# One order of three PSUM banks for all projections, sums of pairs by accumulated transposes, and a norm without the power operation

**Trace summary.** How to read it: one execution, slowest core, us unless ns; L and a number is a source line. 1 busy time by engine, 2 the same in 40 slices (tenths; PEclk the granted TensorE clock), 3 DMA queues, 4 the chain that set the end, 5 groups by cost and what they waited for, 6 DMA issues and landing times.

```text
span 4611.7 us, 69720 instructions
## 1 busy us (share of the span) xinstructions
PE 4180.6 (91%) x21206; PEld 1753.7 (38%) x21206; DVE 3761.7 (82%) x5673; ACT 3241.5 (70%) x5340; POOL 3919.5 (85%) x5162
## 2 busy tenths in 40 slices
PE   3578889999999999999999999999999999998887
PEld 1233334443434343444344444444443434333232
DVE  1278889898989888988888888989898989888662
ACT  1355667777777777777777777777777777767665
POOL 1268889998999999998999989989999989999773
PEclk9789899999999999999999999999999999999898
DMA  2466666666666666665666666666666666655320
GB/s 70 93 136 158 153 143 148 149 148 143 144 150 148 148 143 150 150 148 136 151 147 149 145 142 143 144 149 150 147 140 154 146 146 144 149 129 119 83 62 5
DMA packets 255528, 623.05 MB, mean 135 GB/s; under 512 B 105268, under 2 KB 170676, under 8 KB 255028
## 3 DMA queue, kind: packets, MB, share of 16 engines
q1 hardware_dynamic: 255156, 618.60, 58.5%
HBM read 540.85 MB, written 77.65 MB: 134 GB/s over the span
## 4 chain that ended last, share of the span: by engine, by line
PE 60%; DVE 11%; POOL 10%; issue 8%; ACT 7%; DMA 3%; DVEq 0%; SPq 0%; POOLq 0%; ACTq 0%
PE ps L678 16%; PE ps L742 9%; PE ps L813 6%; PE ps L691 5%; POOL hc L1176 4%; DVE hs L1022 3%; PE ps L802 3%; DVE ps L1007 3%; PE ps L719 3%; ACT hg L893 2%; PE ps L726 2%; DVE acc L1044 2%; PE ps L698 2%; PE ps L684 2%; PE ps L736 1%
## 5 line engine op out<-in xcount | busy, mean ns | idle before, releaser
L1176 POOL TENSOR_TENSOR hc<-hs,cb 128x448 f32<-128x448 f32 x1792 | 2032.6, 1141 | 145.7 <-PE ps L691 83.1
L1022 DVE TENSOR_TENSOR_SCAN hs<-dtb,state,ps 128x448 f32<-128x448 f32 x1536 | 1752.7, 1141 | 53.4 <-POOL state L1181 1.7
L1007 DVE TENSOR_TENSOR ps<-ps,bb 128x448 f32<-128x448 f32 x1792 | 1089.2, 613 | 425.7 <-PE ps L678 424.7
L851 ACT ACTIVATE dtb<-dtb,decay 128x448 f32<-128x448 f32 x1792 | 1097.1, 660 | 89.7 <-DMA dtb<-dt_scratch 87.4
L678 PE MATMUL ps<-dux,pick 128*128 128x448 bf16 x3584 | 1025.3, 367 | 46.4 <-DVE hs L1022 40.8
L893 ACT ACTIVATE hg<-ps,be 128x448 f32<-128x448 f32 x896 | 520.1, 631 | 324.4 <-PE ps L742 314.0
L678 PE MATMUL ps<-duz,pick 128*128 128x448 bf16 x1792 | 636.4, 355 | 0.0
L678 PEld LDWEIGHTS ps<-dux,pick 128*128 128x128 bf16 x3584 | 268.2, 99 | 791.8 <-issue 410.8
L742 PE MATMUL ps<-xn,we 64*128 64x448 f32 x1792 | 551.3, 599 | 16.8 <-ACT hg L893 16.5
L882 ACT ACTIVATE rz<-ps,bnb 128x448 f32<-128x448 f32 x448 | 281.4, 628 | 244.8 <-PE ps L726 244.6
L691 PE MATMUL ps<-hc,gather 128*32 128x448 f32 x3584 | 437.1, 559 | 16.3 <-POOL hc L1176 16.2
(11 more groups left out here) (174 smaller groups left out, 6108.0 us busy)
## 6 DMA issues: line engine op xcount, KB each, us to landing
dtb<-dt_scratch SPq DMA_DIRECT2D x448, 896.0 KB, 6.7
slab<-h_scratch SPq DMA_DIRECT2D x168, 290.0 KB, 8.2
dt_scratch<-sp SPq DMA_DIRECT2D x112, 224.0 KB, 2.0
h_scratch<-h2p SPq DMA_DIRECT2D x168, 112.0 KB
h<-h_scratch SPq DMA_DIRECT2D x56, 336.0 KB, 4.3
h_scratch<-h1s SPq DMA_DIRECT2D x56, 232.0 KB, 2.4
xw<-xn_scratch SPq DMA_DIRECT2D x112, 112.8 KB, 6.1
xw<-xn_scratch SPq DMA_DIRECT2D x112, 112.5 KB, 5.9
```

The costliest lines, as they stand in the source:

```text
L851: A.activation(a, a, ACT.Exp, scale=decay[k % 2][:, i:i + 1]).then_inc(a_ok, 1)
L1007: V.tensor_tensor(bank, bank, bb[:, k % 2, :], ALU.mult).then_inc(bu_ok, 1)
L1022: V.tensor_tensor_scan(rev(hs[:, n % RH, :], d), rev(dtb[i // 4][:, i % 4, :], d), rev(bank, d), state[:, d, i:i + 1] if k % STEPS >= 2 el ...
L1176: P_.tensor_tensor(hc[:, n % 8, :], hs[:, n % RH, :], cb[:, k % 2, :], ALU.mult).then_inc(hc_ok, 1)
```

**Old kernel.**

| | before |
|---|---|
| median of three runs (lowest to highest) | 4603.74 us (4599.36 to 4609.74) |
| profiled execution, its own time / its span | 4613.55 us / 4611.7 us |
| mean granted TensorE clock, share of full | 0.97 |
| TensorE busy | 4180.6 us (91%) |
| VectorE busy | 3761.7 us (82%) |
| ScalarE busy | 3241.5 us (70%) |
| GpSimd busy | 3919.5 us (85%) |
| chain that ended last, shares | TensorE 60%, VectorE 11%, GpSimd 10%, issue 8%, ScalarE 7%, DMA 3% |

**Computes.**

```python
x = relu(sum_p path_p(x) + x)        # 1x1, 3x3, 1x1; batch norm and relu after each
t = x.reshape(8, 3136, 64)
t0 = ln(t)                           # (v - m) / sqrt(var + 1e-5)
xn = ln(t0) * gamma + beta           # the norm inside the attention block
t = t + mamba_f(xn) + flip(mamba_b(flip(xn))) + t0
xt = ln(t)
p, idx = top_k(softmax(xt @ Wr + br), 2); w = p / p.sum()
xe = ln(xt) * ln_g[e] + ln_b[e]
y[e] = gelu(xe @ W1[e] + b1[e]) @ W2[e] + b2[e]
out = t + xt + sum(w[k] * y[idx[k]] for k in (0, 1))
```

**Change tried.** The two lists of TensorE jobs become one, sorted by slot, over three banks taken in turn; a job waits until the job three places before it has been read, by ScalarE or VectorE. The four weighted pair outputs are kept in four buffers, and 16 transposes sum them in PSUM. The norm's root is exp(-0.5 ln(v)) on ScalarE, squared there, then one Newton step of two operations on VectorE. The combination of the routing weights has one GpSimd operation less. All slot tables are changed.

```diff
-WEIGH_AT = (2, 1, 1, 1, 1, 1, 1, 1, 1, 1, 2, 2, 2, 2, 2, 2, 2, 1, 1, ... 1, 2)
-PICK_AT = (1, 0, 0, 0, 1, 0, 0, 0, 0, 0, 1, 1, 1, 1, 1, 1, 1, 0, 0, ... 0, 0)
+WEIGH_AT = (1, 1, 1, 2, 1, 2, 2, 2, 1, 1, 2, 2, 2, 2, 2, 2, 2, 2, 2, 2, 1, ... 2, 2)
+PICK_AT = (0, 1, 0, 1, 1, 1, 1, 1, 1, 1, 1, 1, 1, 1, 1, 1, 1, 1, 1, 1, 0, ... 1, 1)
...
-STEP_AT = {... 'x': -20, 'silu_u': -20, 'dt': -19, 'soft_in': -17, 'bb': -12, 'copy_bb': -10, 'cc': -9, 'copy_cc': -9, 'z': -5, ...}
+STEP_AT = {... 'x': -21, 'silu_u': -21, 'dt': -18, 'soft_in': -17, 'bb': -14, 'copy_bb': -3, 'cc': -10, 'copy_cc': -6, 'z': -5, ...}
-PAIR_AT = (4, 6, 12, 14)
-THIRD_AT = (0, 0, 1, 1, 2, 3, 5, 6, 6, 7, 7, 9, 10, 11, 12, 12)
-FOLD_AT = (6, 7, 8, 10, 10, 13, 13, 13, 14)
+PAIR_AT = (3, 6, 10, 13)
+THIRD_AT = (0, 0, 1, 1, 2, 2, 4, 5, 6, 8, 8, 9, 9, 9, 10, 12)
+FOLD_AT = (6, 7, 7, 8, 9, 11, 11, 13, 13)
-E_AT = {'mean': -2, 'square': 1, 'var': 4, 'power': 4, 'normed': 4, 'tokens_T': 9, 'logits': 10, 'compare': 8, 'places': 11, ... 'parts': 26, 'fold': 48, 'out': 62}
+E_AT = {'mean': -9, 'square': 0, 'var': 0, 'power': 0, 'root': 3, 'refine': 4, 'normed': 3, 'tokens_T': 8, 'logits': 9, 'compare': 8, 'places': 10, ... 'parts': 25, 'fold': 44, 'out': 51}
...
-        YB, MB, AB, RB = 3, 4, 5, (6, 7)
+        YB, AB, RB = 3, 4, (5, 6, 7)
...
+        for what, rank in (("x", 1), ("dt", 2), ("bb", 1), ("cc", 1), ("z", 1)):
+            RING += [(DS * k + STEP_AT[what], rank, what, k, "act") for k in range(LAST)]
+        for what, rank, by in (("tokens_T", 1, "act"), ("logits", 3, "dve"), ("fold", 1, "dve")):
+            RING += [(slots["E", what, of], rank, what, of, by) for of in of_stage["E", what]]
...
-                    if q >= 2:
-                        pe.wait_ge(r_act if RING[q - 2][4] == "act" else r_dve, ring_done[q - 2])
-                    out = ps[RB[q % 2]]
+                    if q >= 3:
+                        pe.wait_ge(r_act if RING[q - 3][4] == "act" else r_dve, ring_done[q - 3])
+                    out = ps[RB[q % 3]]
...
+                    elif what == "fold":
+                        after(ye_dve, upto("E", "down", (of, PAIRS - 1)))
+                        for i in range(PAIRS):
+                            for j in range(KT):
+                                last = MM(out[0:TT, j * 128:(j + 1) * 128], yw[:, i, j * TT:(j + 1) * TT],
+                                          ident[:, :], is_transpose=True, start=(i == 0 and j == 0),
+                                          stop=(i == PAIRS - 1 and j == KT - 1), skip_group_check=True)
...
+                def root(q, r, summed, count, ready):
+                    act.wait_ge(summed, count)
+                    A.activation(r[:, 0], q[:, 0].rearrange("p a k -> p (a k)"), ACT.Ln).then_inc(act_ch, 1)
...
+                    A.activation(r[:, 1], r[:, 0], ACT.Exp, scale=-0.5).then_inc(act_ch, 1)
...
+                    A.activation(r[:, 2], r[:, 1], ACT.Square).then_inc(ready, 1)
...
+                def refine(q, r, ready, count, inverse):
+                    dve.wait_ge(ready, count)
+                    link(V.scalar_tensor_tensor(r[:, 2], q[:, 0].rearrange("p a k -> p (a k)"), -0.5, r[:, 2],
+                                                ALU.mult, ALU.mult))
+                    V.scalar_tensor_tensor(q[:, 1].rearrange("p a k -> p (a k)"), r[:, 2], 1.5, r[:, 1],
+                                           ALU.add, ALU.mult).then_inc(inverse, 1)
...
                 def pair_out(it, i):
...
-                    if i:
-                        after(ye_sum, adds((it, 1) if i == 3 else (back(it), 4 - i)))
-                    out = yw[:, side(it), :] if i == 0 else yw[:, 2 + i % 2, :]
-                    V.scalar_tensor_tensor(out, ps[AB][:, 0:CH], be2[:, i:i + 1], wb[:, i, :], ALU.add, ALU.mult)\
+                    after(r_ps, made("fold", back(it)))
+                    V.scalar_tensor_tensor(yw[:, i, :], ps[AB][:, 0:CH], be2[:, i:i + 1], wb[:, i, :], ALU.add, ALU.mult)\
...
                 def power(st, q, known, count, summed):
...
-                    link(P_.tensor_tensor(q[:, 1].rearrange("p a k -> p (a k)"),
-                                          q[:, 0].rearrange("p a k -> p (a k)"),
-                                          half_pow[0:TT, 0:2 * KT], ALU.pow))
...
-                def add_pair(it, i):
...
-                    P_.tensor_tensor(yw[:, side(it), :], yw[:, side(it), :], yw[:, 2 + i % 2, :], ALU.add)\
-                        .then_inc(ye_sum, 1)
```

More of the change, by code:

```diff
@@ L54 @@
 E_ORD = {"mid": (3, 4, 6, 0, 1, 5, 2), "late": (3, 4, 6, 0, 1, 5, 2), "last": (3, 4, 2, 5, 1, 6, 0)}
-CONV = {"mid": [32 * q - 152 for q in range(NCH)], "first": [-188, -174, -158, -143, -1, 14, 30]}
-ROWS_IN = {"mid": [-186, -178, -167, -145, -113, -78, -50], "first": [-227, -227, -222, -220, -218, -215, -214]}
-TOKENS = {"mid": [32 * q + 160 for q in range(NCH)], "late": [32 * q + 160 for q in range(NCH)], "last": [144, 160, 176, 190, 206, 219, 234]}
+CONV = {"mid": [32 * q - 152 for q in range(NCH)], "first": [-191, -172, -157, -138, -2, 14, 31]}
@@ L58 @@
+ROWS_IN = {"mid": [-187, -178, -167, -154, -116, -88, -52], "first": [-232, -225, -224, -220, -220, -212, -212]}
+TOKENS = {"mid": [32 * q + 160 for q in range(NCH)], "late": [32 * q + 160 for q in range(NCH)], "last": [145, 160, 177, 191, 210, 228, 245]}
 LAST = NB * STEPS
 END = NB * G
-STEP_AT = {'fetch_xw': -28, 'x': -20, 'silu_u': -20, 'dt': -19, 'soft_in': -17, 'bb': -12, 'copy_bb': -10, 'cc': -9, 'copy_cc': -9, 'z': -5, 'soft_le': -18, 'soft_ym': -16, 'soft_log': -14, 'soft_dt': -14, 'part0': -10, 'part1': -9, 'part2': -7, 'put_dt': -8, 'spread0': -5, 'spread1': -3, 'spread2': 1, 'spread3': 1, 'skip': 8, 'gather0': 9, 'gather1': 13, 'gather2': 15, 'gather3': 19, 'gate': 18, 'out_proj': 20, 'add_out': 21}
+STEP_AT = {'fetch_xw': -25, 'x': -21, 'silu_u': -21, 'dt': -18, 'soft_in': -17, 'bb': -14, 'copy_bb': -3, 'cc': -10, 'copy_cc': -6, 'z': -5, 'soft_le': -17, 'soft_ym': -16, 'soft_log': -16, 'soft_dt': -16, 'part0': -11, 'part1': -10, 'part2': -5, 'put_dt': -8, 'spread0': -3, 'spread1': -2, 'spread2': 0, 'spread3': 0, 'skip': 7, 'gather0': 9, 'gather1': 13, 'gather2': 13, 'gather3': 17, 'gate': 17, 'out_proj': 20, 'add_out': 20}
@@ L70 @@
-E_LAST = {'mean': 1, 'square': 2, 'var': 2, 'power': 5, 'normed': 5, 'tokens_T': 9, 'logits': 10, 'compare': 9, 'places': 13, 'lead': 12, 'ask': 15, 'weigh': 17, 'share': 21, 'weights': 20, 'weight_parts': 20, 'parts': 25, 'fold': 48, 'out': 52}
+PAIR_AT = (3, 6, 10, 13)
+THIRD_AT = (0, 0, 1, 1, 2, 2, 4, 5, 6, 8, 8, 9, 9, 9, 10, 12)
+FOLD_AT = (6, 7, 7, 8, 9, 11, 11, 13, 13)
+A_AT = {'cut': -11, 'second': -11, 'put0': -9, 'rem1': -12, 'split1': -8, 'put1': -8, 'rem2': -9, 'split2': -6, 'put2': -5, 'arrange': 1, 'x_in': 16, 'paths': 16, 'mean': 16, 'square': 19, 'var': 17, 'power': 18, 'root': 22, 'refine': 21, 'scaled': 20, 'normed': 22, 'norm_T': 25, 'keep_xn': 24}
@@ new lines @@
+F_AT = {'fetch': -1, 'x_T': 3, 'paths_in': 6, 'rows': 10}
+A_FIRST = {'cut': -24, 'second': -19, 'put0': -13, 'rem1': -19, 'split1': -15, 'put1': -11, 'rem2': -10, 'split2': -7, 'put2': -2, 'arrange': -1, 'x_in': 15, 'paths': 16, 'mean': 19, 'square': 22, 'var': 20, 'power': 18, 'root': 22, 'refine': 23, 'scaled': 29, 'normed': 29, 'norm_T': 34, 'keep_xn': 34}
+E_AT = {'mean': -9, 'square': 0, 'var': 0, 'power': 0, 'root': 3, 'refine': 4, 'normed': 3, 'tokens_T': 8, 'logits': 9, 'compare': 8, 'places': 10, 'lead': 10, 'ask': 11, 'weigh': 15, 'share': 16, 'weights': 18, 'weight_parts': 18, 'parts': 25, 'fold': 44, 'out': 51}
@@ L71 @@
+E_LAST = {'mean': 0, 'square': 2, 'var': 3, 'power': 3, 'root': 6, 'refine': 7, 'normed': 7, 'tokens_T': 10, 'logits': 12, 'compare': 11, 'places': 13, 'lead': 14, 'ask': 17, 'weigh': 18, 'share': 21, 'weights': 20, 'weight_parts': 23, 'parts': 26, 'fold': 43, 'out': 56}
 EXPERTS = 24
@@ L171, in build @@
         pwd = sb("pwd", [TT, 2, 2, KT])
+        rt = sb("rt", [TT, 3, 2 * KT])
+        rtd = sb("rtd", [TT, 3, 2 * KT])
         std = sb("std", [TT, 2, KT])
@@ L392, in build @@
         p_ch, w_ok, d_ok, s_ok, t_ok = (sem(n) for n in ("p_ch", "w_ok", "d_ok", "s_ok", "t_ok"))
-        dn, ye_dve, ye_sum = sem("dn"), sem("ye_dve"), sem("ye_sum")
+        dn, ye_dve = sem("dn"), sem("ye_dve")
+        x_sum, x_root, x_inv, act_ch = sem("x_sum"), sem("x_root"), sem("x_inv"), sem("act_ch")
+        d_sum, d_root, d_inv = sem("d_sum"), sem("d_root"), sem("d_inv")
         stored = [sem("stored0"), sem("stored1")]
@@ L503, in bank_of @@
         def bank_of(what, of):
[L504 to L533, removed]
+            return ps[RB[ring_at[what, of] % 3]]
         with nc.Block() as block:
@@ L673, in pick_du @@
                         pe.wait_ge(dx_ok, 3 * (k + 1))
-                    if n >= 3:
-                        pe.wait_ge(h_ok, n - 2)
+                    if n >= len(BU):
+                        pe.wait_ge(h_ok, n - len(BU) + 1)
                     for a in range(3):
```

(135 more changed lines are left out.)

68 lines of the change are left out of this document (20 added, 48 removed).

**After the run.** Faster: a run takes 5.2% less time than it did.

| | before | after |
|---|---|---|
| median (lowest to highest) | 4603.17 us (4599.36 to 4609.74, 4 runs) | 4364.56 us (4362.81 to 4365.56, 4 runs) |
| ratio to the kernel before, 95% interval | | 0.948 [0.9463, 0.9496] |
| span of the profiled execution | 4611.7 us | 4362.2 us |

The change makes the kernel 5.2% faster, 239 us. The forecast was 4555 us, and its range began at 4480 us.

The account below looks back on a forecast made before the run. Each 74.2 us period was taken as about 20 us led by VectorE, then 54 by TensorE, with GpSimd off the chain. 4604 - 71 (gelu waits) - 15 (GpSimd) + 37 (transposes) = 4555 us, range 4480 to 4635.

Parts of the forecast that it names:

- The gelu waits: Steady part, TensorE's stretch of each period: three gelu evictions, 1.91 us, 107 us over 56 periods; two thirds counted, 71 us gained.
- TensorE runs almost without a gap: Steady part: about 54 us of each 74.2 us period were read as near-gapless TensorE work, interrupted by the gelu.
- The slot tables: Whole kernel: the tables move nearly everything by a few places; could not be priced, only widened the range.
- The transposes and GpSimd: Pair sums: twelve more transposes, 73 us on the chain, half charged, 37 us; GpSimd's relief credited 15 us at the ends.
- The root: Norm: Newton's step and ScalarE's six root operations counted nothing; two GpSimd powers of 1.67 us shared the 15 us credit.
- The rival: Bank order: TensorE waits for late takers on VectorE, transposes cost in full, 4677 us; slower by over 0.2% had chance 0.28.

**Why the prediction was wrong.**

The direction was right; the time, 4364.56 us, lies 115 us below the range that began at 4480, and 190 us below the forecast of 4555. The main cause of the gain is the one order of three banks. With it alone on the kernel before, the time fell by 2.2% (4511.6 against 4613.5 us, ratio 0.9778), 102 of the 239 us. With it alone taken out of the changed kernel, 4.7 of the 5.2% were lost (ratio 0.9951 against 0.948). The difference between the two is that the new slot tables need the banks: they cost 0.5% by themselves (ratio 1.0051) and give 2.2% on top of the banks and the transposes (0.9722 to 0.9503). The transposes and the root do not need them: together they gave 1.0% on the new tables without the third bank (1.0051 to 0.9951).

The step that failed most is the slot tables, which the prediction counted at nothing. Along the runs, adding one part at a time to the kernel before, the banks gave 102 us, the transposes 26, the tables 101 and the root 11. Against the prediction's terms that is 31 us more for the banks, 48 for the transposes and GpSimd, 101 for the tables and 11 for the root.

Step by step:

- **The gelu waits.** The prediction counted three waits for a gelu eviction on TensorE's chain, 1.91 us in each period of 74.2 us (one chunk of 448 tokens), and kept two thirds, 71 us. The banks alone gave 102 us. The three gaps did go: they stood before three other jobs of the ring (the transposes of the routing weights, the z projection and the transposes of the normed tokens), before which TensorE was idle for 72.3 us in the kernel before; with the banks alone no such gap is left. That these gaps are close to the 71 us is luck, since the two thirds were a guess, and most of what they gave came back as another wait: TensorE's waits for VectorE's scan grew from 40.8 to 128.8 us, and its idle time fell by only 25 us in all (431 to 406, span less busy). The reading that failed is "TensorE runs almost without a gap": its busy time was taken for work. With the banks alone TensorE's busy time fell from 4180.6 to 4109.4 us with the same matmuls, 59 of these 71 us in the gelu projections (551.3 to 492.0 us). These waits for a bank were inside the busy time, and the chain showed only those that ended in a gap. In the profiles of the two kernels the span fell by 96 us (4611.7 to 4515.6): 37 us of them came between the scan steps 21 and 106 of 112, 21 us ahead of them and 38 us behind, where the last scan steps and the last image's experts run. The Trainium skill warns of this measure on its page "Perfetto Trace Analysis", section "Identifying the Most-Contended Engine": the share of time in which TensorE shows a matmul is a poor measure of how near it is to its roofline, since matmuls are pipelined. This trace agrees: 96% busy in the steady part before, and yet 5.2% to be had with more matmuls. The section "Matmuls" of the same page of the Trainium skill wants independent matmuls to rotate through the banks, so that one eviction overlaps the next matmuls; the 551.3 and 492.0 us are what two and three banks make of it here.
- **The slot tables.** The prediction said that it could not price them and counted nothing. This is the largest term that was missed: with banks, transposes and the power on GpSimd the kernel took 4485.3 us on the old tables (the last image's expert tables aside) and 4382.9 us on the new ones, 101 us by the ratios. It needs the transposes as well as the banks: with the banks, and the pair sums left on GpSimd, the new tables and the root together gave 1.2% (0.9778 to 0.9657). Why the tables help is not shown. A period can be cut in two at the product with the gate that ends each scan step: before, VectorE was busy for 34.22 of 34.91 us in one half, and the other half was 39.34 us long and led by TensorE, which made it likely that moving TensorE's work across would shorten the sum; no run moved that work alone. With banks and transposes the new tables take 3.7 us from that longer half and add 1.9 us to the other, 1.84 us a period in all; but they also move the gate, and with it the border between the halves, by one slot, so only the sum is sure. Which entries of the tables do it was not tried.
- **The transposes and GpSimd.** The prediction charged 37 us for twelve more transposes a chunk and credited 15 us for GpSimd's relief, a loss of 22 us. The full price of the transposes was well sized: the busy time of the transposes of the pair sums grew from 35.1 to 107.4 us, 72 us, where the chain had given 73 us. But the sum had the wrong sign. On the old tables the transposes gave 0.56% more (0.9778 to 0.9722, 26 us, with the last image's expert tables changed too; of the 27 us between the two profiled spans 15 came between the scan steps 21 and 106, ahead of those tables). With the pair sums alone put back into the changed kernel it lost 1.8%, 81 us; in its trace TensorE waits 53.7 us for GpSimd's additions. That GpSimd was off the chain holds for the stretch of the kernel before that the prediction read, 2300 to 2400 us, and not for what the banks made of it: of the chain that ended last it had 10% before, 19% with the banks alone, 9% with the transposes added on the old tables, and 24% in the kernel after.
- **The root.** The prediction counted nothing for Newton's step and let the two powers share in the 15 us. With the power alone put back into the changed kernel it took 4382.9 us, ratio 0.9503 [0.9487, 0.9519] against 0.948 [0.9463, 0.9496]: some 0.23%, 11 us, and the intervals overlap. This term was small, as forecast.
- **The rival.** That one order would make TensorE wait for late takers on VectorE, for 4677 us, did not happen: TensorE's idle time before a job that waited for VectorE to read the third convolutions' sums fell from 18.0 us before to 16.3 with the banks alone and 4.8 in the kernel after. What grew on VectorE is the wait for the scan, which belongs to the three banks of the scan's inputs and not to the ring.

What stays open is how the 101 us of the tables divide, and how much of the 81 us belongs to the additions and how much to the earlier slot of the four transposes.

**What to carry to other kernels.**

A TensorE that shows 96% busy, as here, may still be waiting: compare the busy time of one group of matmuls with that of the same group where it runs through (1.02 against 1.54 us for the same four matmuls here) before you call the engine full. PSUM banks that are split by purpose are worth pooling into one order first (102 us here), and the schedule should be tuned again behind it: here the new tables were worth 2.2% with the pooled banks and the transposes and cost 0.5% without them. So in this kernel the schedule could not be judged apart from the buffers that it runs on, nor the buffers by the waits that the chain happened to show.

**What was not expected of the hardware.**

The same 1792 matmuls had nearly the same mean duration (599 and 594 ns) with two banks and with three, while their busy time was 551.3 and 492.0 us: a wait between two matmuls shows in the overlap and not in the duration of one. Twelve transposes of 273 ns each added 1.31 us to a run of four (0.60 us for four, 1.91 us for sixteen on the timeline), 0.11 us each, so most of one transpose's recorded duration overlaps with that of the next.
